# Four edits to a fused six-layer decoder kernel: denominators of the first attention moved to GpSimd and TensorE, the first query group of the long attention split in two phases, low-order products interleaved, dummies rearranged

**Trace summary.** How to read it: one execution, slowest core, us unless ns; L and a number is a source line. 1 busy time by engine, 2 the same in 40 slices (tenths; PEclk the granted TensorE clock), 3 DMA queues, 4 the chain that set the end, 5 groups by cost and what they waited for, 6 DMA issues and landing times.

```text
span 259.6 us, 7719 instructions
## 1 busy us (share of the span) xinstructions
PE 248.1 (96%) x3299; PEld 205.2 (79%) x3299; DVE 192.8 (74%) x438; ACT 166.3 (64%) x327; POOL 130.0 (50%) x82
## 2 busy tenths in 40 slices
PE   7998699999899999999999999999999999999996
PEld 6766545556577999998999998999999999994383
DVE  4797955646489888889878899878888964564663
ACT  4796624465766666656657777756665757784472
POOL 0388000110108586665786997866666866750020
PEclk9999979999899999999999999999999999999999
DMA  6997058000000000000000000000000000000000
GB/s 192 407 344 282 4 166 270 14 0 3 0 0 4 3 0 3 3 3 3 0 3 5 3 3 0 4 3 3 3 0 3 4 3 3 3 0 3 1 3 5
DMA packets 4380, 11.34 MB, mean 44 GB/s; under 512 B 933, under 2 KB 1589, under 8 KB 4090
## 3 DMA queue, kind: packets, MB, share of 16 engines
q1 hardware_dynamic: 4056, 10.58, 11.9%
q10 hardware_dynamic: 290, 0.27, 0.4%
HBM read 10.82 MB, written 0.03 MB: 42 GB/s over the span
## 4 chain that ended last, share of the span: by engine, by line
PE 78%; DVE 14%; ACT 4%; issue 1%; DMA 1%; DVEq 0%; ACTq 0%
PE bank L1160 9%; PE bank L1510 8%; PE bank L1555 8%; PE bank L1512 8%; PE bank L1511 8%; PE bank L1540 8%; PE bank L1542 8%; PE bank L1471 7%; DVE ctxT_lo L471 2%; PE bank L1576 2%; PE bank L1732 1%; DVE cm L491 1%; DVE cm L653 1%; DMA x<-in_x 1%; DVE acc L512 1%
## 5 line engine op out<-in xcount | busy, mean ns | idle before, releaser
L910 POOL TENSOR_TENSOR prob<-prob 128x1024 f16<-128x1024 f32 (+1 forms) x50 | 102.0, 2043 | 41.0 <-ACT prob L1072 40.9
L1070 ACT ACTIVATE prob<-bank 128x512 f16<-128x512 f32 (+1 forms) x100 | 59.2, 592 | 50.7 <-DVE bank L687 47.5
L687 DVE TENSOR_TENSOR bank<-bank,shift 128x512 f32<-128x512 f32 x94 | 65.0, 699 | 25.6 <-PE bank L1512 24.5
L1510 PE MATMUL bank<-qk_hi,ctxT_hi 128*128 128x128 f16 x388 | 69.9, 220 | 0.1
L1512 PE MATMUL bank<-qk_hi,ctxT_lo 128*128 128x128 f16 x388 | 69.9, 220 | 0.0
L1511 PE MATMUL bank<-qk_lo,ctxT_hi 128*128 128x128 f16 x388 | 69.9, 219 | 0.0
L653 DVE TENSOR_REDUCE cm<-bank 128x1 f32<-128x512 f32 (+1 forms) x96 | 58.6, 648 | 3.4 <-PE bank L1471 3.3
L1072 ACT ACTIVATE prob<-bank 128x512 f32<-128x512 f32 (+1 forms) x100 | 59.5, 595 | 0.0
L1540 PE MATMUL bank<-ctx_hi,prob 128*128 128x129 f16 x392 | 49.7, 220 | 0.0
L1542 PE MATMUL bank<-ctx_lo,prob 128*128 128x128 f16 x392 | 49.6, 219 | 0.0
L1542 PEld LDWEIGHTS bank<-ctx_lo,prob 128*128 128x128 f16 x392 | 38.4, 98 | 4.6
(11 more groups left out here) (397 smaller groups left out, 375.0 us busy)
## 6 DMA issues: line engine op xcount, KB each, us to landing
w<-in_ctx SPq DMA_DIRECT2D x4, 512.0 KB, 7.6
w<-in_w SPq DMA_DIRECT2D x2, 1024.0 KB
ctx<-in_ctx SPq DMA_DIRECT2D x2, 256.0 KB, 4.7
ctx<-in_ctx SPq DMA_DIRECT2D x1, 512.0 KB, 5.6
wv<-in_L_attn_Wv SPq DMA_DIRECT2D x1, 512.0 KB, 10.1
w<-in_w SPq DMA_DIRECT2D x2, 256.0 KB, 2.7
ew<-in_ew SPq DMA_DIRECT2D x1, 512.0 KB
w<-in_wq4n SPq DMA_DIRECT2D x1, 512.0 KB, 10.6
```

What stands on the lines that cost most here:

```text
L687: v.tensor_tensor(o, o, over(shift4[:, g % 4, :], 4), ALU.add).then_inc(sig("shifted4"), 1)
L910: g.tensor_tensor(pl4[:, s, 0:width], P[:, s, 0:width], ph4[:, s, 0:width], ALU.subtract).then_inc(sig("prob4_lo"), 1)
L1070: a.activation(ph4[:, s, at], bank[2 * s + j][:, 0:width], ACT.Exp, scale=SOFT).then_inc(sig("prob4_hi"), 1)
L1510: mm(o, ctxT_hi[:, tile, :], qk_hi[:, at], start=(i == 0), stop=False)
```

**Starting point.**

| what | before |
|---|---|
| time, median of 3 (range) | 263.14 us (262.35 to 265.61) |
| time of the profiled execution, its span | 261.4 us, 259.6 us |
| busy share of TensorE, VectorE, ScalarE, GpSimd | 96%, 74%, 64%, 50% |
| chain that ended last, by engine | TensorE 78%, VectorE 14%, ScalarE 4% |
| GpSimd's subtraction for the low probabilities of a position (line 910) | 50 times, mean 2043 ns |
| VectorE's addition of the shift (line 687) | 94 times, mean 699 ns |
| one high-order and two other score products (lines 1510 to 1512) | 388 times each |

**Task.**

```python
# sublayer 1: one head over 6272 keys
x = x + softmax((q Wq.T + bq) (ctx Wk.T).T / sqrt(128)) (ctx Wv.T + bv) Wo.T + bo   # q = layernorm(x)
# sublayer 2: 8 heads over the 64 tokens; sublayer 3: 16 causal heads and a top-2 mixture of experts
# sublayer 4: sixteen heads over the same keys
qh = jnp.einsum('bqd,hdk->hbqk', q, w_q)
kh = jnp.einsum('bsd,hdk->hbsk', k, w_k)
vh = jnp.einsum('bsd,hdv->hbsv', v, w_v)
attn = jax.nn.softmax(jnp.einsum('hbqk,hbsk->hbqs', qh, kh) / sqrt(128), axis=-1)
out = jnp.einsum('hbqs,hbsv->hbqv', attn, vh)        # then proj_w, proj_b
# sublayer 5: linear attention over the 64 tokens; sublayer 6: a top-2 mixture of experts
```

**Modification.** First attention: VectorE no longer sums the probabilities of all chunks; GpSimd sums those of chunks 0 to 3, and TensorE sums those of chunks 4 to 6 with single-column products (`summed1`); VectorE only folds the GpSimd sum. The sum of the value bias moves to GpSimd, ahead; the low half of the last tile moves to VectorE; some small VectorE operations move into the loop, and several take a form with two tensor operands. Sublayer 4: the first group works in two phases. Positions 0 and 1 use a shift from the first four strips, the other positions of the group the shift from all 13; the sums of positions 0 and 1 are kept apart and scaled by one exponential of the difference when the pair is finished. All strips of the group go to VectorE (before, eight were copied by ScalarE and compared in half precision), and the shifts of all its blocks are added by TensorE (before, those of position 0 alone). The low products of position n-2 are interleaved with the high ones of n-1. Some dummies are added between the small sublayers, and five near the end are removed. The core of the diff:

```diff
@@ -494,28 +504,38 @@
                 ins.then_inc(sig("max1_part"), 1)
...
+                            ALU.subtract).then_inc(sig("last_chunk_lo"), 1)
             dve.wait_ge(*after("max1_row"))
             own(v.reduce_max(mrow1[:], bank[7][0:1, 0:128].rearrange("p (h q) -> p q h", h=2), AX))
-            v.tensor_scalar(shift1[0:1, :], mrow1[:], -1.0 / UP, HEADROOM * ROOT, ALU.mult, ALU.add).then_inc(
-                step("shift1"), 1)
+            v.scalar_tensor_tensor(shift1[0:1, :], mrow1[:], -1.0 / UP, eps[0:1, 3:4].broadcast_to([1, 64]), ALU.mult,
+                                   ALU.add).then_inc(step("shift1"), 1)
...
                     sig("prob1_lo"), 1)
-                if b == 2:
-                    own(v.tensor_tensor(acc[:, 0, 0:512], p1[:, 0, :], p1[:, 1, :], ALU.add))
-                elif b > 2:
-                    own(v.tensor_tensor(acc[:, 0, 0:512], acc[:, 0, 0:512], p1[:, b - 1, :], ALU.add))
-            own(v.tensor_tensor(acc[:, 0, 0:256], acc[:, 0, 0:256], acc[:, 0, 256:512], ALU.add))
-            v.tensor_tensor(acc[:, 0, 0:128], acc[:, 0, 0:128], acc[:, 0, 128:256], ALU.add).then_inc(step("acc1"), 1)
...
+            dve.wait_ge(sig("sum1"), SUMMED - 1)
+            for w in (256, 128):
+                own(v.tensor_tensor(acc[:, 0, 0:w], acc[:, 0, 0:w], acc[:, 0, w:2 * w], ALU.add))
+            v.tensor_tensor(acc[:, 0, 0:64], acc[:, 0, 0:64], acc[:, 0, 64:128], ALU.add).then_inc(step("acc1"), 1)
             dve.wait_ge(*after("u1"))
             v.tensor_copy(UT[:], bank[7][:, 0:64]).then_inc(step("UT"), 1)
-            dve.wait_ge(sig("rows_loaded"), 16)
-            v.reduce_sum(bvg[:], row("L0_attn_bv").rearrange("p (e j) -> p e j", j=8), AX).then_inc(sig("wvg"), 1)
...
-
-            strip_max(0, cm[:, 0, 0:1], 128)
-            for i in range(3):
-                strip_max(i + 1, cm[:, 0, i + 1:i + 2])
-            compare(1)
-            strip_max(4, cm[:, 0, 4:5])
-            compare(2)
-            dve.wait_ge(sig("strip_max"), FIRST)
-            v.reduce_max(m4[:, 1:2], cm[:, 0, 0:FIRST], AX)
-            compare(3)
-            dve.wait_ge(sig("compared"), 3)
-            own(v.tensor_tensor(best[:, 0:512], best[:, 0:512], best[:, 512:1024], ALU.max))
-            own(v.reduce_max(m4[:, 0:1], best[:, 0:512], AX))
-            own(v.scalar_tensor_tensor(m4[:, 0:1], m4[:, 0:1], UP, m4[:, 1:2], ALU.mult, ALU.max))
-            v.tensor_scalar(shiftcols[:], m4[:, 0:1].broadcast_to([128, 128]), -1.0 / UP, HEADROOM * ROOT,
-                            ALU.mult, ALU.add).then_inc(sig("shiftcols"), 1)
-            dve.wait_ge(sig("qk4_ps"), 2)
-            later = bank[QUERY_BANKS[1]][:, 0:QUERIES[1][1] - QUERIES[1][0]]
-            v.tensor_scalar(qk_hi[:, slice(*QUERIES[1])], later, QK_UP, None, ALU.mult).then_inc(sig("qk4_hi"), 1)
+            def first_shift(phase, strips):
+
+                for i in strips:
+                    strip_max(i, cm[:, 0, i:i + 1], strip_width(i))
+                dve.wait_ge(sig("strip_max"), strips[-1] + 1)
+                own(v.reduce_max(m0[:, phase:phase + 1], cm[:, 0, 0:strips[-1] + 1], AX))
+                v.scalar_tensor_tensor(shift0[:, phase, :], m0[:, phase:phase + 1].broadcast_to([128, 128]), -1.0 / UP,
+                                       eps[:, 3:4].broadcast_to([128, 128]), ALU.mult, ALU.add).then_inc(sig("shift0"), 1)
+
+            first_shift(0, range(4))
+            first_shift(1, range(4, STRIPS))
+            v.tensor_tensor(m0[:, 2:3], m0[:, 0:1], m0[:, 1:2], ALU.subtract).then_inc(sig("gap"), 1)
...
-            v.tensor_scalar(qk32[:, slice(*QUERIES[1])], later, QK_UP, None, ALU.mult).then_inc(sig("qk4_32"), 1)
...
             for n, (kind, g, b) in enumerate(POSITIONS):
-                if kind == "block" and b == 0:
+                due = [x for x in STREAM[n] if x == (g, STRIPS) and b == 0 and kind == "block"]
+                for x in due:
+                    shift_rows(g)
+                if kind == "block" and b == 0 and g:
                     dve.wait_ge(sig("strip_max"), strip_number(g, STRIPS) + 1)
-                if n == 1:
+                if n >= CHUNKS:
                     shifted(n)
-                    strips_done(0)
-                elif n > 1:
-                    shifted(n)
-                if n:
-                    strips_done(n)
+                strips_done(n, due)
+                if n == EARLY_BLOCKS + 1:
+                    dve.wait_ge(sig("weighted_lo"), EARLY_BLOCKS)
+                    v.tensor_copy(early4, bank[5][:, 0:D + 1]).then_inc(sig("early4"), 1)
@@ -873,11 +886,24 @@
...
-            for c in range(CHUNKS + 1):
-                n = CHUNK if c < CHUNKS else 1
+            bv = row("L0_attn_bv").rearrange("p (e j) -> p e j", j=8)
+            half_sums = bv_sums[:].rearrange("p (e j) -> p e j", j=4)
+            for c in range(CHUNKS):
                 pool.wait_ge(sig("chunk_hi"), c + 1)
-                g.tensor_tensor(ctx_lo[:, CHUNK * c:CHUNK * c + n, :], chunk[c][:, 0:n, :],
-                                ctx_hi[:, CHUNK * c:CHUNK * c + n, :], ALU.subtract).then_inc(sig("chunk_lo"), 1)
+                g.tensor_tensor(ctx_lo[:, CHUNK * c:CHUNK * c + CHUNK, :], chunk[c][:, 0:CHUNK, :],
+                                ctx_hi[:, CHUNK * c:CHUNK * c + CHUNK, :], ALU.subtract).then_inc(sig("chunk_lo"), 1)
+                if c == 0:
+                    pool.wait_ge(sig("rows_loaded"), 16)
+                    own(g.tensor_tensor(half_sums, bv[:, :, 0:4], bv[:, :, 4:8], ALU.add))
+                    own(g.tensor_tensor(half_sums[:, :, 0:2], half_sums[:, :, 0:2], half_sums[:, :, 2:4], ALU.add))
+                    g.tensor_tensor(bvg[:], half_sums[:, :, 0], half_sums[:, :, 1], ALU.add).then_inc(sig("bvg"), 1)
+
+            for b in range(1, SUMMED):
+                pool.wait_ge(sig("prob1"), b + 1)
+                if b > 1:
+                    pool.wait_ge(sig("sum1"), b - 1)
+                g.tensor_tensor(acc[:, 0, 0:512], acc[:, 0, 0:512] if b > 1 else p1[:, 0, :], p1[:, b, :],
+                                ALU.add).then_inc(sig("sum1"), 1)
@@ -1087,14 +1113,7 @@
                 a.activation(u4T[:, 0:w], bank[4 + p % 2][:, 0:w], ACT.Copy).then_inc(sig("u4T"), 1)
 
...
-            for i in range(8):
-                half = i % 2
-                if i == 6:
-                    act.wait_ge(sig("compared"), 1)
-                act.wait_ge(sig("first_scores"), i + 1)
-                at = slice(512 * half, 512 * half + 512)
-                a.activation(pair[:, i // 2 % 2, at] if i > 1 else best[:, at], bank[FIRST_BANKS[i]][:, :], ACT.Copy,
-                             scale=1.0 / UP).then_inc(sig("first_copied"), 1)
@@ -1106,6 +1125,11 @@
                 if kind == "block" and b == 4 and g % 2 == 0 and g:
                     turned_copy(g // 2 - 1)
                 exponentials(n)
+                if n == 0:
+                    queries4(1)
+                if n == 3:
+                    act.wait_ge(sig("gap"), 1)
+                    a.activation(m0[:, 3:4], m0[:, 2:3], ACT.Exp, scale=SOFT).then_inc(sig("factor"), 1)
                 if n == LATE_QUERIES:
@@ -1280,14 +1307,25 @@
             for b in range(4, CHUNKS + 1):
                 scores1(b)
                 shifted1(b)
+            den1 = bank[1][0:64, 0:1]
+
+            def summed1(b):
+
+                for j in range(CHUNK if b < CHUNKS else 1):
+                    at = slice(64 * j, 64 * j + 64)
+                    mm(den1, P_hi[:, b, at], ctx_hi1[:, 0, D:D + 1], start=(b == SUMMED and j == 0), stop=False)
+                    mm(den1, P_lo[:, b, at], ctx_hi1[:, 0, D:D + 1], start=False, stop=False)
+
             for b in range(CHUNKS + 1):
                 ins = weighted1(b)
+                if b == SUMMED:
+                    pe.wait_ge(sig("ones_column"), 1)
+                    summed1(b)
             ins.then_inc(step("u1"), 1)
+            for b in range(SUMMED + 1, CHUNKS + 1):
+                summed1(b)
             pe.wait_ge(*after("acc1"))
-            for j in range(2):
-                mm(bank[1][0:64, 0:1], acc[:, 0, 64 * j:64 * j + 64], ones[:, 0:1], start=(j == 0), stop=False)
-            mm(bank[1][0:64, 0:1], p1[:, CHUNKS, 0:64], ones[:, 0:1], start=False, stop=True).then_inc(
-                step("den1"), 1)
+            mm(den1, acc[:, 0, 0:64], ones[:, 0:1], start=False, stop=True).then_inc(step("den1"), 1)
             busy(1, 3)
             pe.wait_ge(*after("UT"))
@@ -1433,13 +1472,12 @@
             ins.then_inc(step("z3b_ps"), 1)
 
 
-            busy(2, 3)
-            fold4(10, 11, 12, 13)
             busy(1, 3)
-            fold4(14, 15, 16)
+            fold4(10, 11, 12, 13, 14, 15, 16, 17)
+            busy(4, 3)
             pe.wait_ge(*after("xn4"))
             nc.tensor.transpose(bank[2][:, 0:64], xn[:], ident[0:64, 0:64]).then_inc(step("xnT4_ps"), 1)
-            fold4(17)
+            busy(1, 3)
             pe.wait_ge(*after("xnT4"))
```

(179 more changed lines are left out.)

105 lines of the change are left out of this document (61 added, 44 removed).

**Estimate beforehand.** TensorE was taken to bound the long attention, single dependencies the stretch before it. First attention 3.2, clock about 1, first group 3.8, rest 0.3, less 0.7 for waits, sum to 7.6 us saved: 255.5 us, range 252.8 to 260.0.

**Effect.** The edit cost 1.0% of the run time.

| | before | after |
|---|---|---|
| median (range) of 20 runs of each | 264.78 us (260.18 to 268.69) | 265.77 us (263.54 to 270.6) |
| ratio to before, 95% interval | | 1.0105 (1.0068 to 1.0142) |
| profiled execution, its span | 261.4 us, 259.6 us | 265.74 us, 263.9 us |

The kernel became slower by 1.05%, about 2.8 us, where 7.6 us less was forecast.

The account below looks back on a forecast made before the run.

Parts of the forecast that it names:

- the allowance for new waits: Whole kernel: 0.7 us taken off the forecast gain for waits that the change would newly add.
- Additions leave VectorE, so the first attention gets 3.2 us shorter: First attention: four of VectorE's 0.61 us additions and the 1.13 us bias sum leave the chain; about 3.2 us with the shift.
- The shift row takes a third of its 0.96 us in the new form: First attention: the shift for one row of 64 takes a third of 0.96 us, saving another 0.6 us.
- The single-column products and folding cost 1.0 us: First attention: folding and the single-column products give back some 1.0 us of what the moved additions save.
- If TensorE idles less, about 1 us at the clock: Behind the first attention: seven dummies took 2.83 us at the slower clock; less TensorE idling ahead saves about 1 us.
- The first group gives 3.8 us: Long attention's first query group: first low products come about 5.5 us earlier, less 1.7 us for TensorE's added shifts.
- The interleaving gives nothing: Long attention: TensorE is busy 105.93 of 106 us from 124 to 230 us, so reordering saves nothing.
- The feared waits for GpSimd's low probabilities: Long attention: low products, wanted 0.9 us earlier, wait 0.25 us in each of 50 positions, giving 268 us; slower: chance 0.04.
- The tail brings 0.3 us: End of the kernel: the rest, tail and copies, saves 0.3 us.

**Why the prediction was wrong.**

**The outcome and its main cause.** The kernel became slower, ratio 1.0105 (1.0068 to 1.0142), where 3% less was forecast. The main cause lies in the first attention: its edits alone, on the kernel before, give 1.0144 (1.0046 to 1.0241); the change with the first attention put back gives 0.9956 (0.9898 to 1.0014). VectorE operations that read their operands from SBUF wait there for GpSimd's instructions, and the change put them into their way: a tile of 128 by 128 took 1.82 us and, behind it, a row of 64 numbers 1.77 us, both ahead of the first exponential; three operations on a few columns took 1.23 to 1.25 us each beside GpSimd's new sums. With the first two alone moved to other engines the first attention took 14.9 us instead of 17.0 (13.7 before). With all these meetings taken away and the arithmetic kept, the kernel takes 0.9959 of the time before; 1.7 of the 4.2 us that this profile is shorter than the changed kernel's are TensorE's full clock in the small sublayers. In profiles the changed kernel is 4.3 us longer than the one before, where 7.6 us less was forecast. Of these 11.9 us the first attention has 6.5 (3.3 more instead of 3.2 less) and the first group of the long attention 5.8 (2.0 more instead of 3.8 less, read up to position 18); the rest (clock, tail, the allowance for new waits) nearly cancels.

**Additions leave VectorE, so the first attention gets 3.2 us shorter.** This is the step that failed first. From the maximum of the scores to x1, the first attention's result, it went from 13.7 to 17.0 us. The sum priced every operation at its length in the trace before, or alone, gave the tile's low half that moves to VectorE no price, and did not ask what GpSimd runs at that moment. In the trace before GpSimd had been idle from 25.0 us on (its last subtraction ended there, x1 came at 34.1); the sums put it to work exactly beside VectorE's subtractions, so nothing ran in parallel: its first addition takes 1.78 us, starting behind a subtraction of VectorE's, and VectorE's next operation ends with it.

**The shift row takes a third of its 0.96 us in the new form.** The 0.96 us were themselves such a wait, though the old form reads one tensor from SBUF and not two: the row ended at 22.23 us, GpSimd's running subtraction at 22.19. Alone the new form needs 0.21 us (measured at 28.63 us with GpSimd's instructions in quarters, when GpSimd was idle). So the price of the form was right, but neither form was spared the wait. In the change the row took 1.77 us, because the tile ahead of it, itself waiting until 22.49 us, let it start only when GpSimd's next subtraction (22.30 to 24.40 us) had begun. On ScalarE it took 0.35 us.

**The single-column products and folding cost 1.0 us.** Nearly right: 34 of them took 1.2 us, 35 ns each. It is a price that grows: with TensorE summing all chunks there were 98, which took 3.75 us, and ate much of what the missing meetings gave. In no variant was the first attention shorter than before: 13.7 us before, 14.3 and 15.0 in two profiles with all sums on TensorE, 14.9 with the shift row and the last tile alone moved, 17.0 in the change.

**If TensorE idles less, about 1 us at the clock.** The seven dummies did shrink, from 2.83 to 1.62 us. But TensorE idled more, not less: between 20.7 and 24.5 us, waiting for the late shift row, it was busy 1.44 of 3.8 us (3.25 in the same window before), and the granted clock stood at 1.2 GHz from 23.4 to 30.2 us and again from 61.0 to 64.4 us. A half clock in the small sublayers has a price that the runs show: from x1 to the normalised x3, the input of the sixteen-head attention, it is 31.6 us before and 31.8 us in the change, each with one such stretch of 3.4 us; 33.2 us with 6.8 us of it, in the first attention's edits alone; and 30.1 to 30.3 us in the four variants that stayed at full clock there (first attention put back; no meetings; the group's shifts on ScalarE as well; shift row and last tile alone moved). So the gain of about 1 us that was forecast behind the first attention was there for the taking, and the change only moved the stretch. That the half clock is the cause of the first attention's loss does not fit: the wait for the shift row begins at 20.7 us at full clock, and with the first attention's edits alone, where the clock was full until 27.5 us and low for 3.4 us instead of 6.8, the row took the same 1.76 us and the first attention 16.8 us instead of 17.0. Why the change with the first attention put back stayed at full clock, while the kernel before, with nearly the same work up to 34 us, did not, is open; four of its ten executions did not stay there either (mean clock 0.981 to 0.987, 264.5 to 265.1 us; the other six 1.000, 260.4 to 262.9 us).

**The first group gives 3.8 us.** The early start came, the gain did not last. A position is one group of queries against one chunk of keys. From the normalised x3 to position 0 the time fell from 8.6 to 4.0 us, 4.6 us gained. The first low products, the milestone of the forecast, came 2.9 us nearer to x3 (15.9 us instead of 18.8) where 3.8 was expected. But up to position 18 the time rose from 66.2 to 68.1 us. The step that failed: the start of the first low products was taken as a milestone whose advance is kept, when in a stretch bound by TensorE only TensorE's time counts. What was put off had to be done after all. Between position 2 and 18 TensorE did 7 strips more than before (1.7 us; before, they were done ahead), 8 shift products (1.7 us), waited 1.9 us, nearly all of it behind the second shift, and 1.1 us in other places, 0.7 of them at 133.3 us, behind VectorE's scaling of the early sums, which stood behind GpSimd for 1.84 us. That is 6.4 of the 7.0 us. With the shifts on ScalarE one of these waits went: position 3 came 1.5 us nearer to position 2.

**The interleaving gives nothing.** Right: 3.12 us for a position against 3.14. The feared waits for GpSimd's low probabilities, which would have given 268 us, did not come either; the slower outcome came by another way.

**The tail brings 0.3 us.** Mis-sized: from position 51 to the end it is 1.2 us less (28.6 to 27.4). The chain before had the dummies themselves in it, 0.54 and 0.75 us.

**What to carry to other kernels.**

Before an operation is moved, look at what GpSimd runs at its new place: a VectorE operation of 0.2 us with two operands in SBUF took up to 1.8 us here, as long as GpSimd's work let it (in two rows one operand was enough), and short operations on the critical chain do better on ScalarE, or read from PSUM. Work given to GpSimd beside such operations is not parallel. In a stretch bound by TensorE, add up what TensorE has to do in all and when it idles; an early milestone that was reached by putting work off is no gain.

**What was not expected of the hardware.**

- VectorE's wait for GpSimd can outlast the instruction that runs: with GpSimd's work cut into pieces of 0.65 us, issued one behind the other, an operation that I estimate at 0.3 us by its shape took 5.82 us, and ended with the last piece. In the long attention of the same kernel an operation got in after one piece (0.47 us). The page SBUF — State Buffer of the Trainium skill, section Who interferes with whom, lets the blocked one wait for the instruction that holds the ports; here the measurement goes further.
- An operation with a single tensor from SBUF can wait as well: a row of 64 numbers took 0.95 us instead of about 0.2, a tile of 128 by 128 took 1.84 us instead of 0.34 out of PSUM, and each ended within 0.1 us of GpSimd's instruction. Reductions out of SBUF beside a running GpSimd instruction took their 0.16 to 0.17 us.
- The wait goes to the next operation of that kind when the first is moved away: after the shift had gone to ScalarE, the subtraction of one column by another took 1.80 us.
- In several variants the granted clock stayed at 2.4 GHz for the whole span, while the kernel before had a half-clock stretch of 3.4 us in two places of its profile.
